# Attention product of a graph-network kernel with the transposed exponents stationary

## The edit

The roles of the operands of the context product are exchanged: the transposed exponents (128 x 128 blocks) become stationary, and the values of one head with two columns of ones behind them (66 columns) move. The context of three heads comes out with nodes on partitions, the row sums beside it; VectorE takes the reciprocals and writes the normalised context to `cx`, once per three heads, in place of the normalisation of every unit's exponents. TensorE then turns the context back by 12 transposes per pair, in four groups, and ScalarE and VectorE drain these as high and low part. Units go graph by graph (`unit`), the bias of the values is multiplied by Wf once and added to the output's bias, and the output product goes tile by tile. The diff, without semaphore declarations and the set-up of the bias, and with most unchanged lines left out:

```diff
@@ -53,8 +53,10 @@
 HY_STEP = 12
-CONTEXT = (7, 11)
-LATER = (4, 8)
+TURN_STEP = 10
+LATER = (3, 6, 9)
+HX = HD + 2
+TURNS = ((0, 2), (2, KC))
 NORM = 13
@@ -77,8 +79,8 @@
 def unit(n):
-    c, g, side = n // 4, (n // 2) % 2, n % 2
-    return c, g, side, 2 * c + side
+    g, head = n // NH, n % NH
+    return head // 2, g, head % 2, head
@@ -121,7 +123,8 @@
         layer0 += [("S", s)] * (s < UNITS) + [("PT", s - 2)] * (s >= 2)
-    layer0 += [("D", t) for t in range(T)]
+        layer0 += [("C", 0), ("C", 1)] * (s == TURN_STEP)
+    layer0 += [("D", 0), ("C", 2), ("C", 3), ("D", 1), ("D", 2), ("D", 3)]
     layer0 = [(x, n % 3) for n, x in enumerate(layer0)]
@@ -175,10 +178,11 @@
     hT_hi, hT_lo = sb("hT_hi", [P, KC, W], F32R), sb("hT_lo", [P, KC, W], F32R)
-    qT, kT, v_sb = sb("qT", [P, KC, W]), sb("kT", [P, KC, W]), sb("v_sb", [P, T, H])
+    qT, kT, v_sb = sb("qT", [P, KC, W]), sb("kT", [P, KC, W]), sb("v_sb", [P, T, NH, HX])
+    cx = sb("cx", [P, T, NH, HD])
     probs = sb("probs", [P, 4, 2, NODES])
     probsT = sb("probsT", [P, 3, 2, NODES])
-    nmax, rsum, rinv = sb("nmax", [P, 4, 2]), sb("rsum", [P, 4, 2]), sb("rinv", [P, 4, 2])
+    nmax, rinv = sb("nmax", [P, 4, 2]), sb("rinv", [P, 2 * KC])
     y = sb("y", [P, T, H])
@@ -213,6 +217,8 @@
+    bv_b = e_sb[:, :, :].rearrange("p s h -> p (s h)")[:, 0:KC * P].rearrange("p (c n) -> p c n", c=KC)
     cT_hi, cT_lo = hT_hi, hT_lo
...
@@ -411,8 +417,7 @@
             for q in range(2):
-                normalised = (pn0_done, pn1_done)[q]
-                pe.wait_ge(normalised.sem, normalised.upto(p0, n + 1))
+                pe.wait_ge(exp_done.sem, exp_done.upto(p0, 2 * n + q + 1))
                 for k in range(2):
@@ -424,15 +429,29 @@
                 pe.wait_ge(v_done.sem, v_done.upto(p0, T))
-            if n == 0 and due(p0 - 1, KC):
-                pe.wait_ge(clo_done.sem, clo_done.upto(p0 - 1, KC))
-            if n % 4 == 0 and c > 0:
-                pe.wait_ge(clo_done.sem, clo_done.upto(p0, c))
-            for k in range(2):
-                last = nc.tensor.matmul(ctx[side * HD:(side + 1) * HD, g * NODES:(g + 1) * NODES],
-                                        v_sb[:, 2 * g + k, head * HD:(head + 1) * HD], probsT[:, n % 3, k, :],
-                                        start=k == 0, stop=k == 1)
+            if n % KC == 0 and n > 0:
+                pe.wait_ge(cx_done.sem, cx_done.upto(p0, n // KC))
+            elif n == 0 and due(p0 - 1, 4):
+                pe.wait_ge(cx_done.sem, cx_done.upto(p0 - 1, 4))
+            for q in range(2):
+                place = (q * KC + n % KC) * HX
+                for k in range(2):
+                    last = nc.tensor.matmul(ctx[:, place:place + HX], probsT[:, n % 3, k, seg(q)], v_sb[:, 2 * g + k, head, :],
+                                            start=n % KC == 0 and q == 0 and k == 0, stop=False, skip_group_check=True)
             last.then_inc(pv_done.sem, 1)
+        def turn(k):
+            g, chunks = k // 2, range(*TURNS[k % 2])
+            if used_before(p0, "C", k):
+                pe.wait_ge(*reader_done(p0, "C", k))
+            pe.wait_ge(cx_done.sem, cx_done.upto(p0, 2 * g + 2))
+            o = bank_of("C", k)
+            for n, c in enumerate(chunks):
+                for t in range(2):
+                    rows = cx[:, 2 * g + t, :, :].rearrange("p h d -> p (h d)")
+                    last = nc.tensor.transpose(o[:, n * NODES + t * P:n * NODES + (t + 1) * P], rows[:, seg(c)], ident[:, :])
+            last.then_inc(use0.sem, 1)
@@ -470,6 +489,13 @@
                 gather(n, p2)
+        if isinstance(p0, int) and p0 == 0:
+            pe.wait_ge(w_in[w_names.index("Wf")].sem, 16)
+            pe.wait_ge(bv_rows.sem, 1)
+            for c in range(KC):
+                last = nc.tensor.matmul(bank[7][:, 0:H], bv_b[:, c, :], stage[w_names.index("Wf")][:, c, :],
+                                        start=c == 0, stop=c == KC - 1)
+            last.then_inc(bv_mm.sem, 1)
         if p1 is not None:
@@ -514,32 +540,33 @@
                 gather(s - FIRST - 1, p1)
-        def output(t, chunks):
-            for c in chunks:
+            if p0 is not None and s == TURN_STEP:
+                turn(0)
+                turn(1)
+        def output(t):
+            if used_before(p0, "D", t):
+                pe.wait_ge(*reader_done(p0, "D", t))
+            if t % 2 == 0:
+                pe.wait_ge(chi_done.sem, chi_done.upto(p0, t + 2))
+                pe.wait_ge(clo_done.sem, clo_done.upto(p0, t + 2))
+            for c in range(KC):
                 last = project(bank_of("D", t), "Wf", t, c)
-            return last
+            last.then_inc(use0.sem, 1)
                 pe.wait_ge(w_lo_done.sem, len(w_names))
-            pe.wait_ge(chi_done.sem, chi_done.upto(p0, KC - 1))
-            pe.wait_ge(clo_done.sem, clo_done.upto(p0, KC - 1))
-            for t in range(3):
-                if used_before(p0, "D", t):
-                    pe.wait_ge(*reader_done(p0, "D", t))
-                output(t, range(KC - 1))
+            output(0)
+            turn(2)
+            turn(3)
         if p1 is not None:
         if p0 is not None:
-            pe.wait_ge(chi_done.sem, chi_done.upto(p0, KC))
-            pe.wait_ge(clo_done.sem, clo_done.upto(p0, KC))
-            for t in range(3):
-                output(t, [KC - 1]).then_inc(use0.sem, 1)
-            for t in range(3, T):
-                pe.wait_ge(*reader_done(p0, "D", t))
-                output(t, range(KC)).then_inc(use0.sem, 1)
+            for t in range(1, T):
+                output(t)
...
@@ -628,12 +657,29 @@
-        def context_low(c):
-            dve.wait_ge(pv_done.sem, pv_done.upto(p0, 4 * c + 4))
-            dve.wait_ge(chi_done.sem, chi_done.upto(p0, c + 1))
-            nc.vector.scalar_tensor_tensor(cT_lo[:, c, :], ctx[:, :], bv_c[:, c:c + 1], cT_hi[:, c, :].bitcast(F32),
-                                           ALU.add, ALU.subtract).then_inc(clo_done.sem, 1)
+        def context_leave(j):
+            g, first = j // 2, KC * (j % 2)
+            dve.wait_ge(pv_done.sem, pv_done.upto(p0, KC * j + KC))
+            if j % 2 == 0 and g == 0 and due(p0 - 1, 4):
+                dve.wait_ge(use0.sem, use0.upto(p0 - 1, filled("C", 3)))
+            o = ctx[:, 0:2 * KC * HX].rearrange("p (n e) -> p n e", e=HX)
+            chain_d0b.link(dve, nc.vector.reciprocal(rinv[:, :], o[:, :, HD]), p0)
+            nc.vector.tensor_tensor(cx[:, 2 * g:2 * g + 2, first:first + KC, :].rearrange("p q h d -> p q (h d)"),
+                                    o[:, :, 0:HD], rinv[:, :].unsqueeze(2).broadcast_to([P, 2 * KC, HD]),
+                                    ALU.mult).then_inc(cx_done.sem, 1)
+        def turned(tile, k):
+            chunks = slice(*TURNS[k % 2])
+            return tile[:, chunks, (k // 2) * NODES:(k // 2 + 1) * NODES]
+        def context_low(k):
+            dve.wait_ge(use0.sem, use0.upto(p0, filled("C", k)))
+            dve.wait_ge(chi_done.sem, chi_done.upto(p0, k + 1))
+            o = bank_of("C", k)[:, 0:(TURNS[k % 2][1] - TURNS[k % 2][0]) * NODES].rearrange("p (c n) -> p c n", n=NODES)
+            nc.vector.tensor_tensor(turned(cT_lo, k), o, turned(cT_hi, k).bitcast(F32), ALU.subtract).then_inc(clo_done.sem, 1)
@@ -670,6 +716,9 @@
                 weights_low(3, len(w_names))
+            if isinstance(p0, int) and p0 == 0 and slot == NEXT_SLOT - 1:
+                dve.wait_ge(bv_mm.sem, 1)
+                nc.vector.tensor_tensor(bf_b[:, :], bank[7][:, 0:H], bf_b[:, :], ALU.add).then_inc(bias_done.sem, 1)
             if pn is not None and slot == NEXT_SLOT:
@@ -691,20 +740,14 @@
                 acc_leave(q, p1)
-            if p0 is not None and 0 <= s - 1 < UNITS:
-                n = s - 1
-                dve.wait_ge(exp_done.sem, exp_done.upto(p0, 2 * n + 2))
-                nc.vector.reciprocal(rinv[:, n % 4, :], rsum[:, n % 4, :]).then_inc(rinv_done.sem, 1)
+            if p0 is not None and s == TURN_STEP + 1:
+                context_low(0)
+                context_low(1)
             if p0 is not None and s < UNITS:
                                         AX.X, ALU.max, negate=True).then_inc(max_done.sem, 1)
-            if p0 is not None and 0 <= s - 1 < UNITS:
-                n = s - 1
-                dve.wait_ge(rinv_done.sem, rinv_done.upto(p0, n + 1))
-                nc.vector.tensor_scalar(probs[:, n % 4, 1, :], probs[:, n % 4, 1, :], rinv[:, n % 4, 1:2], None,
-                                        ALU.mult).then_inc(pn1_done.sem, 1)
             for t in at(GATE_STEPS, s) if p1 is not None else ():
@@ -756,17 +799,18 @@
                                         X[:, t, 0, :, :, :].rearrange(flat), ALU.subtract).then_inc(r_done.sem, 1)
-            if p0 is not None and s in CONTEXT:
-                context_low(CONTEXT.index(s))
+            if p0 is not None and s in (5, 8, 11, 14):
+                context_leave((s - 5) // KC)
```

(52 more changed lines are left out.)

## What the kernel has to compute

```python
x, adj = ...            # (32, 256, 384) f32, (32, 256, 256) bool
h = relu(layernorm(x))
# layer 0: masked attention, 6 heads of 64
q = heads(h @ Wq + bq); k = heads(h @ Wk + bk); v = heads(h @ Wv + bv)
scores = einsum('bhqd,bhkd->bhqk', q, k) / sqrt(64)
probs = softmax(scores + where(adj, 0, -9e15)[:, None], axis=-1)
ctx = einsum('bhqk,bhkd->bhqd', probs, v)
x = x + (merge_heads(ctx) @ Wf + bf)
h = relu(layernorm(x))
# layer 1: graph attention with 12 heads of 32 (tanh, leaky scores, masked softmax, elu) and a sigmoid gate
x = x + graph_attention(h, adj)
```

## The kernel as it stood

| | us |
|---|---|
| time, median of 3 runs (1828.8 to 1842.79) | 1832.18 |
| span of the profiled execution | 1851.8 |
| TensorE busy (PE) | 1643.0 (89%) |
| weight loads of TensorE (PEld) | 1213.1 (66%) |
| VectorE busy (DVE) | 1251.6 (68%) |
| ScalarE busy (ACT) | 932.2 (50%) |
| GpSimd busy (POOL) | 731.1 (39%) |

### Profiler output for the unedited kernel

The page is one execution under the profiler, slowest core; times in us unless marked ns, Lnnn a source line. Parts: engine busy times, 40 slices in busy tenths (PEclk is TensorE's granted clock), DMA queues, the critical chain, the costliest instruction groups (busy, mean ns, idle before and its releaser), DMA issues.

```text
span 1851.8 us, 35395 instructions
## 1 busy us (share of the span) xinstructions
PE 1643.0 (89%) x12064; PEld 1213.1 (66%) x12064; DVE 1251.6 (68%) x3112; ACT 932.2 (50%) x2183; POOL 731.1 (39%) x813
## 2 busy tenths in 40 slices
PE   5998999899898998999999899998999899899734
PEld 4575857668586675857667585775857667585634
DVE  3446857668586766857677685766858668675857
ACT  3655454545546455453555546355553645546231
POOL 4123525335243353524335243443615335243344
PEclk9997979979799998979989898997979979898967
DMA  4000100001000010100001000010100001000000
GB/s 137 1 23 1 41 0 22 21 1 40 0 20 20 0 40 0 40 0 19 20 0 40 0 28 11 0 40 0 40 0 20 20 0 40 0 9 12 1 17 18
DMA packets 37645, 34.28 MB, mean 19 GB/s; under 512 B 18400, under 2 KB 37600, under 8 KB 37600
## 3 DMA queue, kind: packets, MB, share of 16 engines
q1 hardware_dynamic: 37600, 33.71, 6.0%
HBM read 21.12 MB, written 12.58 MB: 18 GB/s over the span
## 4 chain that ended last, share of the span: by engine, by line
issue 40%; PE 30%; POOL 16%; DVE 11%; ACT 1%; DMA 1%; POOLq 0%; SPq 0%; DVEq 0%; ACTq 0%
PE bank L405 7%; PE bank L336 5%; PE bank L338 4%; PE bank L337 4%; POOL part L936 3%; POOL hy L991 2%; PE bank L432 2%; POOL X L1000 2%; PE bank L406 2%; POOL G L1008 2%; POOL xb L971 2%; DVE h L625 2%; PE bank L387 2%; PE bank L417 2%; DVE Mp L577 2%
## 5 line engine op out<-in xcount | busy, mean ns | idle before, releaser
L577 DVE SCALAR_TENSOR_TENSOR Mp<-bank,d_neg,adj_n 128x256 bf16<-128x256 f32 x768 | 315.5, 474 | 30.9 <-PE bank L356 30.7
L405 PE MATMUL bank<-kT,qT 64*128 64x256 f32 x768 | 306.3, 483 | 19.1 <-DVE hT_lo L687 19.1
L701 DVE TENSOR_REDUCE nmax<-bank 128x2 f32<-128x512 f32 x192 | 132.2, 688 | 218.9 <-PE bank L406 218.7
L865 ACT ACTIVATE probs<-bank,nmax 128x256 f32<-128x256 f32 x384 | 178.1, 470 | 194.1 <-DVE nmax L701 194.0
L432 PE MATMUL bank<-probsT,v_sb 128*64 128x256 f32 x768 | 205.5, 464 | 51.9 <-DVE hT_lo L635 51.9
L1000 POOL TENSOR_TENSOR X<-G,X 128x792 bf16<-128x792 f32 x64 | 109.3, 1708 | 337.2 <-ACT X L896 337.2
L387 PEld LDWEIGHTS bank<-X,Mp 128*128 128x128 bf16 x4608 | 173.1, 103 | 42.4 <-issue 32.3
L405 PEld LDWEIGHTS bank<-kT,qT 64*128 64x128 f32 x768 | 128.4, 209 | 110.1 <-issue 62.4
L387 PE MATMUL bank<-X,Mp 128*128 128x66 bf16 x4608 | 190.2, 202 | 7.0 <-DVE Mp L577 7.0
L417 PE MATMUL bank<-ident,probs 128*128 128x128 f32 x768 | 147.0, 325 | 51.7 <-ACT probs L865 50.9
L432 PEld LDWEIGHTS bank<-probsT,v_sb 128*64 128x64 f32 x768 | 88.4, 159 | 124.3 <-issue 105.9
(11 more groups left out here) (142 smaller groups left out, 3929.9 us busy)
## 6 DMA issues: line engine op xcount, KB each, us to landing
x_sb<-in_x SPq DMA_DIRECT2D x16, 768.0 KB, 4.7
out<-hy SPq DMA_DIRECT2D x32, 384.0 KB, 2.4
adj_u<-in_adj SPq DMA_DIRECT2D x16, 128.0 KB, 4.5
adjT_u<-in_adjT SPq DMA_DIRECT2D x16, 128.0 KB, 2.5
y<-in_Wq SPq DMA_DIRECT2D x1, 576.0 KB, 6.0
hr<-in_Wk SPq DMA_DIRECT2D x1, 576.0 KB, 9.9
hy<-in_Wv SPq DMA_DIRECT2D x1, 576.0 KB, 9.9
gl<-in_Wf SPq DMA_DIRECT2D x1, 576.0 KB, 10.8
```

Of the source, the lines that this page charges most:

```text
L405: nc.tensor.matmul(o_q, qT[rows, c, seg(t)], kT[rows, c, g * NODES:(g + 1) * NODES], start=True, stop=False)
L577: last = nc.vector.scalar_tensor_tensor(Mp[:, n % 2, k, j, :], o[:, k * NODES:(k + 1) * NODES], d_neg[:, t, head + k:head + k + 1], adj_n[ ...
L701: nc.vector.tensor_reduce(nmax[:, s % 4, :], o[:, :].rearrange("p (q k) -> p q k", q=2), AX.X, ALU.max, negate=True).then_inc(max_done.sem, 1)
L865: nc.scalar.activation(probs[:, s % 4, q, :], o[:, q * NODES:(q + 1) * NODES], ACT.Exp, bias=nmax[:, s % 4, q:q + 1], accum_out=rsum[:, s ...
```

## Timing with the edit

The edit cost 8.9% of the run time.

The changed kernel takes 1994.13 us (1992.4 to 1999.03) where the kernel before took 1830.49 us beside it: a ratio of 1.0889, 95% interval 1.0846 to 1.0933. It is slower by 164 us. The profiled execution spans 1990.6 us, and TensorE's mean granted clock is 0.849 where it was 0.902. TensorE knows two levels here, 1.0 (2.4 GHz) and 0.5 (1.2 GHz) of full speed, so the time at the lower one can be worked out: 1851.8 x (1 - 0.902) x 2 = 363 us before, 1990.6 x (1 - 0.849) x 2 = 601 us after. That is the largest piece of the loss.

The account below looks back on a forecast made before the run. TensorE was taken to bound the stage where one pair's attention runs beside the previous pair's graph layer. 1832 + 50 (TensorE work) - 25 (exponents wait) - 40 (VectorE wait) - 20 (clock) = 1797 us, range 1710 to 1855.

Parts of the forecast that it names:

- The slow clock: TensorE's clock behind the wait for ScalarE's exponents: with the first stall shorter, some should come back, gaining 20 us.
- The price of the slow clock before: Clock at a mean of 0.58 over 10 us behind the exponents wait: about 4 us a pair, 60 us in all.
- The wait for ScalarE's exponents: TensorE's stall of 50.9 us: to shrink by 25 us in all, not vanish, since the copy of X awaits GpSimd.
- The product was to cost 0.1 us more a unit: TensorE's context product: from 1.08 us to an estimated 1.05 to 1.25 us a unit, 0.1 us more.
- the 1.5 us of the sum: The product's added TensorE time per pair; with 1.6 us for turning transposes, about 50 us over 16 pairs.
- its strongest way to the slower side: Product's 128-column loads don't hide, 1.5 us a unit; turning transposes wait for draining: about 1865 us; slower overall 0.20.
- The wait for VectorE's draining: TensorE's 51.9 us stall for the context's low half: should mostly go, saving 40 us.
- The shorter softmax: Attention gets shorter: ScalarE loses normalising and two accumulator reads, 0.87 us a unit, and VectorE its half.

## Review

### Why the prediction was wrong

The forecast was 1797 us against 1832 before; the kernel takes 1994 us. The main cause of the loss is TensorE's clock: once it has fallen behind a wait, it comes back later with the new product. In step 7 of 15 of the 16 pairs TensorE stands idle for about 4 us (3 us before) until ScalarE, held in a copy by GpSimd, has made the next exponents, and the granted clock falls to 0.5. With the new product it stays there for 27.3 us, with the old one for 13.7 or 20.5 us in most pairs of the kernel before and for 10.2 us in most pairs of the changed kernel with the product alone put back. In the first pair, a wait of 8.45 us that the set-up of the change makes is followed by 61.4 us at 0.5, where the kernel before keeps its clock. Over the span 601 us ran at half speed in place of 363 us. Two runs show that it is the product and the clock together: with the product alone put back the changed kernel took 1815.55 us in place of 1955.46 us, and 267 us ran at half speed in place of 559 us (both kernels without the waits for instructions told below); with the product as changed but the wait of step 7 filled with idle matmuls it took 1804.54 us. The same filling was worth 3.0% to the kernel before and 7.8 points to the changed one. The old product with the wait filled too was not run in the changed kernel, so what the product costs there at full clock stays open.

Point by point:

- **The slow clock was taken for a gain of 20 us.** The step read: the wait gets shorter, so some of the slow clock comes back. This is the step that failed, and with the wrong sign. It asked only how long TensorE stands idle ahead of the fall. It did not ask what TensorE executes afterwards, in the stretch in which the clock must come back. Up to the last few us that stretch holds no projections, but scores, transposes and the product that the change rewrites, with a few small bf16 products between. That the slow clock would cost more was in no term of the sum; it came to 238 us more at half speed, 119 us of lost work. The price of the slow clock before was read too low as well: 60 us, from one window of 10 us, where stretches of 13.7 to 20.5 us lose 7 to 10 us a pair.
- **The wait for ScalarE's exponents was to shrink by 25 us; it grew from 50.9 to 70.8 us**, with the 8.4 us of the first pair among them. That the copy behind it waits for GpSimd was read rightly, and so was that the change leaves it. But shortening ScalarE's other work cannot help an engine that is held by a third. In one pair of either trace, TensorE comes to that wait 32.3 us after the first scores in both, while GpSimd's product begins 33.4 us after them in place of 31.9 us.
- **The product was to cost 0.1 us more a unit.** Alone, a unit takes 0.94 us to the next instruction in place of 1.01 us, so this looked even better than forecast. What was missed is that two units back to back, whose heads lie in different halves of 64 output partitions, ran at once in the old form: eight records in 1.09 us, where four take 1.08 us. The new form uses all 128 output partitions, and two units back to back take 1.90 us where one takes 1.00 us. This comes up nearly three times a pair, so I estimate 0.8 us x 3 x 16, some 40 us at full clock. In all the product kept TensorE busy for 258.3 us in place of 205.5 us, part of it by the clock. (Also, 0.1 us for 12 units is 1.2 us a pair, not the 1.5 us of the sum.) The Trainium skill says that small matmuls in different tiles of the array run concurrently (TensorE: Matmul & The Clock Gate, section "Part 3: Packing small matmuls — row/col tiling"), and the run with the old product put back agrees, with that 1.09 us.
- **The stationary loads.** The forecast named them as its strongest way to the slower side, with 1.5 us a unit and 1865 us. At full clock a unit that stands alone costs no more than the old one; at half clock it takes 1.8 us. So the right part was named, but without the clock, and whether the loads are what sets the pace was not tried. The Trainium skill says that fast weight load brings no gain for fp32 (TensorE: Matmul & The Clock Gate, section "Weight-path perf modes — Fast Weight Load (FWL) and DoubleRow"). The trace is in keeping with it: at full clock a 128x128 load of the product in fp32 took 192 ns, one of the transposes 140 ns, and one in bf16 95 to 100 ns.
- **The wait for VectorE's draining was to lose 40 us; it went altogether, 51.9 us.** This was right. The product that next writes the bank stands further behind the draining, and the turning transposes brought no wait of their own.
- **The shorter softmax was to help, and it does.** The kernel before with the normalisation left out took 2.5% less. With the old product put back, the rest of the change is worth 1.7%.
- **Not foreseen: the set-up of the bias.** GpSimd waits for the new output bias, and the row maxima and exponents of the first pair come late behind it. That is the wait of 8.45 us and the 61.4 us at 0.5, by estimate up to 39 us of lost time (8.45 + 61.4 / 2). It is read from the trace; no run takes it away.
- **Not foreseen: TensorE loads its loop again on every pass.** 134 instruction packets arrive where 24 did, and 12 passes begin with up to 2.7 us of standing still, 28.5 us in all. Filler ahead of the loop took that wait away, and 2.8 points with it. The Trainium skill says that instructions are refilled in blocks of 16 KiB and that a taken branch whose target is not held must wait until it is fetched (Runtime: NRT & Kernel Launch, section "Instruction fetch mechanics"). The packets here, 2.20 MB in 134, have that size. When a loop has to wait is not settled: with the wait of step 7 filled the changed kernel received 135 packets and waited for none at the loop's head, and with the loop of the kernel before moved so that it should have touched one block more, no reload came.

By the ratios, the waits for instructions are 2.8 points, the product 7.8, and the rest of the change gives back 1.7; together 8.9%, the measured loss. These are steps along one chain of runs, so they must add up; taken away in another order, the pieces could have other sizes.

That it is the mixture of instructions in the slow stretch, and not the exact place of the wait, that holds the clock down is shown only so far that the product alone changes the length, behind the wait of step 7 and behind that of the first pair. Which property of it does so was not tried.

### What to carry to other kernels

Where the clock column of a window falls behind a wait, read two things: how long the engine stood idle, and what it executes until the clock is back. A rewrite of the instructions in that stretch is priced at half speed, and it can lengthen the stretch. Here it was cheaper to fill one short wait with idle matmuls than to rebuild the work behind it: that alone made the kernel before 3.0% faster, and with it and the waits for instructions taken away the changed kernel, 8.9% slower as it stands, was 1.6% faster than the kernel before. A set-up that runs once counts too, if the first pair waits for it and loses the clock. Before taking a product that fills half of the output partitions as badly used, look whether two of them already run at once.

### What the runs showed of the hardware

- TensorE can be busy for 27 us on end and stay at 0.5, and for over 50 us in the first pair (10.00 of 10 us busy in each window from 60 to 110 us, clock 0.50). In the 27 us it ran mainly scores, fp32 transposes and the new product. The clock rose as the bf16 gathering products of layer 1 and the turning transposes had begun. With the old product in its place it rose after 10.2 us in most pairs.
- Matmuls with 64 stationary columns whose outputs lie in different halves of the partitions overlap nearly fully: at full clock eight records took 1.09 us and four 1.08 us, at half clock 1.98 and 1.97 us.
- A loop of 1720 TensorE instructions waited 28.5 us in all for its instructions at its 12 returns, and not at all with 110 idle instructions ahead of it, though packets went on coming in the first half of the span. With five matmuls more in the loop 135 packets came, and again no wait.
